# Column exponents of a Sinkhorn attention kept in five places of four heads, with a new order of work on every engine

## The chip, the cores and the metric

One Trainium2 chip, all 8 NeuronCores; each core runs the same program on its own 8 of the 64 images and writes its own part of the output. The time is that of the slowest core in device microseconds, as a median over runs. No core waits for another.

## What is computed

The reference, cut to what matters. `LN` is a layer norm without gain, `heads` splits 192 channels into 12 heads of 16.

```python
h = concat([cls, patchify(x) @ W + b, txt])       # 64 images, 1 + 196 + 77 = 274 tokens, 192 channels
hn = LN(h)
q, k, v = heads(hn @ Wq + bq), heads(hn @ Wk + bk), heads(hn @ Wv + bv)
scores = q @ k.T / sqrt(16)                       # 12 heads x 274 x 274
u = v_ = 0
for _ in range(3):                                # Sinkhorn in the log domain
    u  = log_mu - logsumexp(scores + u[:, None] + v_[None, :], axis=-1) + u
    v_ = log_mu - logsumexp(scores + u[:, None] + v_[None, :], axis=-2) + v_
attn = exp(scores + u[:, None] + v_[None, :]) * 274
y = heads_back(attn @ v) @ Wo + bo + hn
h = h + (ln_g * (y - mean(y)) / sqrt(var(y) + 1e-12) + ln_b)
h = h + gelu(LN(h) @ W0 + b0) @ W1 + b1           # W0, W1, b0, b1 scaled by mixing factors
```

## The kernel before

Scores of an image are 27 tiles of 128 x 274: for each group of four heads, eight tiles of 128 query (or key) rows and one that packs the last 18 rows of the four heads. They are computed three times. FIRST (`S0`): scores, a negated row maximum on the DVE (`max_tile`), an exponent on ScalarE that only keeps its row sums. The logs of these sums are split in three bf16 parts (`logs`), turned on TensorE (`turn_logs` "L"), copied out and put as further rows into `q_stack` by DMA. COLUMNS (`S1`): the same for columns with those rows in, and here the exponents are kept, in `G`; their logs ("M") go into `k_stack`. PLAN (`S2`): no maximum, exponents kept in `PL`. The remaining Sinkhorn steps are sums over kept exponents: `h4` (27 + 27 half matmuls over `PL`), `t4` (turn), `h5` (72 matmuls over `G`), `a_rows` (Ln and Exp on ScalarE), `t5`, `h6` (over `PL`), `t6`, then `context` 0 and 1, which multiply `G` by the weighted values `v_w` (eight heads, then four). `a_row` also goes through HBM (`store_rows`) and comes back spread over partitions (`spread_rows` to `a_spread`); the DVE multiplies the context by it.

Around this stand the embedding (`embed`, banks `E_0`, `E_1`), layer norms (statistics on the DVE, the power -1/2 on GpSimd in `rstd`), the turned tokens (`turn_hn`, `turn_h2`), `project` (`QK_0` to `QK_2`), whose results the DVE takes (`take_qk`) and GpSimd splits into bf16 parts (`split_left`), before `stack_parts` puts them into the stacks with 24 DMAs of SyncE (12 + 6 with part 0, 6 with part 1), `values`, `out_proj`, `ffn_up` 0 to 5 with a gelu each on ScalarE, `ffn_down` 0 to 2.

The order of work is written out by hand for each engine in its `one_pass(it)`: a pass works on images `it` to `it + 5` at once, and every engine runs its list in order. `PE_PASS` repeats TensorE's list, and `Schedule` counts from it which of four score banks and three work banks each job gets, and so what each semaphore must have reached. `G` and `PL` hold one image each. In `exp_tile` the first column exponent (tile 0) waits for `context` 0 of the image before, tile 18 for `context` 1. ScalarE ends a pass with `log_sums`, `a_rows`, then six gelus (their table is loaded in front of the first, the table with exp and log behind the last), and `copy_sums` 2 between the next first exponents. GpSimd's pass is `rstd` c, `split_left` 0 to 2, `rstd` f, `add_output_bias`, `rstd` b, `residuals`; in two early passes it ends with the mixing factors and the scaling of the FFN weights (`mix_factors`, `scale_up`, `scale_down`). SyncE's is in the diff.

## Time and profile before

| | |
|---|---|
| median of 3 runs | 625.75 us (625.5 to 625.78) |
| the profiled execution | 622.3 us; span of its slowest core 620.6 us (cores 605.1 to 620.6) |
| busy: TensorE, its weight loads, DVE, ScalarE, GpSimd | 513.5, 314.9, 368.5, 373.8, 129.2 us |
| mean granted TensorE clock by core | 0.847 (slowest core) to 0.878 (fastest) |
| DMA | 25.19 MB, 33852 packets, the data all by SyncE's queue |

Busy times are unions over the span of the slowest core; a matmul's record is longer than the interval at which matmuls follow each other. The granted clock has two levels, 0.5 (1.2 GHz) and 1 (2.4 GHz); a mean between them is a mixture.

### The profile page before, as it was taken

To read this page: it belongs to the slowest core of one execution; us is meant where nothing else is said; L and a number is where in the kernel's file an instruction comes from. 1 tells how busy PE (TensorE), PEld (TensorE's weight loads), DVE (VectorE), ACT (ScalarE), POOL (GpSimd) and SP (SyncE) were. 2 spreads that over 40 slices of the span, in tenths; PEclk is the share of its full clock that TensorE was granted. 3 is DMA by queue.
4 is the path that set the end of the run, shared out by engine and by line. 5 is a ranking of instruction groups with operands and counts; after the bars stand their busy time and mean duration, and the time that the engine had idled before them with its cause. 6 is when DMAs were issued, how large, how long until landed. Compare 5 with 4: busy or idle time off the path is not lost.

```text
span 620.6 us, 13438 instructions; the slowest of 8 cores (605.1 to 620.6 us)
## 1 busy us (share of the span) xinstructions
PE 513.5 (83%) x4800; PEld 314.9 (51%) x4800; DVE 368.5 (59%) x1263; ACT 373.8 (60%) x1460; POOL 129.2 (21%) x208
## 2 busy tenths in 40 slices
PE   4457259985999989998999789989998799869956
PEld 3435015542665556655656465645555245525646
DVE  5443667466856688567755687488547753762150
ACT  0112557756668677867675777686676676663312
POOL 3328639500040105010501041103100100011010
PEclk9777655799669999998799899995699569968978
DMA  7422130023002200221012201200111000000000
GB/s 173 108 78 52 36 90 6 6 62 90 3 5 59 73 27 6 73 60 39 6 51 64 57 5 45 72 18 3 38 54 42 2 3 26 18 3 15 29 0 28
DMA packets 33852, 25.19 MB, mean 41 GB/s; under 512 B 6449, under 2 KB 32314, under 8 KB 33786
## 3 DMA queue, kind: packets, MB, share of 16 engines
q1 hardware_dynamic: 33786, 24.34, 14.6%
q8 instruction: 38, 0.62, 0.4%
q14 instruction: 28, 0.23, 0.1%
HBM read 10.57 MB, written 2.81 MB: 22 GB/s over the span
## 4 chain that ended last, share of the span: by engine, by line
PE 48%; ACT 16%; SPq 10%; DVE 8%; DMA 7%; POOL 5%; issue 4%; ACTq 0%; DVEq 0%; POOLq 0%
PE score L685 10%; ACT G L1056 9%; PE sums_bank L700 7%; SPq L450 5%; PE work L849 5%; PE work L888 4%; DMA a_spread<-a_rows_dram 3%; PE work L873 3%; PE work L823 3%; ACT score L1056 3%; PE work L797 2%; PE sums_bank L710 2%; PE work L831 2%; POOL out_sb L560 2%; ACT PL L1056 2%
## 5 line engine op out<-in xcount | busy, mean ns | idle before, releaser
L1056 ACT ACTIVATE score<-score,neg_r 128x274 f32<-128x274 f32 x216 | 99.7, 463 | 108.3 <-DVE neg_r L1201 107.3
L685 PE MATMUL score<-k_stack,q_stack 96*128 96x274 bf16 (+1 forms) x384 | 99.6, 334 | 31.3 <-DMA k_stack<-qk_parts 19.1
L1056 ACT ACTIVATE G<-score,neg_c 128x274 f32<-128x274 f32 x216 | 102.2, 503 | 28.9 <-DVE neg_c L1201 16.6
L1201 DVE TENSOR_REDUCE neg_r<-score 128x1 f32<-128x274 f32 x216 | 85.5, 433 | 55.6 <-PE score L685 46.2
L1201 DVE TENSOR_REDUCE neg_c<-score 128x1 f32<-128x274 f32 x216 | 87.4, 438 | 21.1 <-PE score L685 13.9
L1056 ACT ACTIVATE PL<-score 128x274 f32<-128x274 f32 x216 | 82.8, 432 | 22.6 <-PE score L685 19.1
L685 PEld LDWEIGHTS score<-k_stack,q_stack 96*128 96x128 bf16 (+1 forms) x384 | 33.4, 104 | 84.2 <-ACT PL L1056 22.3
L685 PE MATMUL score<-q_stack,k_stack 99*128 99x274 bf16 x192 | 50.9, 316 | 25.5 <-ACT G L1056 20.8
L888 PE MATMUL work<-tok_w_sb,x_sb 128*128 128x192 f32 (+1 forms) x192 | 46.6, 409 | 16.6 <-DMA h_sb<-in_cls 9.1
L585 POOL TENSOR_TENSOR rstd_b<-mv_b,minus_half 128x3 f32<-128x3 f32 x8 | 7.1, 883 | 233.9 <-DVE mv_b L1356 233.9
L1056 ACT ACTIVATION_READ_ACCUMULATOR PL<-score 128x1 f32 x216 | 52.0, 241 | 0.0
L888 PEld LDWEIGHTS work<-tok_w_sb,x_sb 128*128 128x128 f32 (+1 forms) x192 | 39.4, 220 | 21.3 <-issue 12.3
L685 PEld LDWEIGHTS score<-q_stack,k_stack 99*128 99x128 bf16 x192 | 17.8, 100 | 59.2 <-ACT G L1056 45.4
L1056 ACT ACTIVATION_READ_ACCUMULATOR G<-score,neg_c 128x1 f32 x216 | 47.4, 220 | 0.0
L1056 ACT ACTIVATION_READ_ACCUMULATOR score<-score,neg_r 128x1 f32 x216 | 43.7, 202 | 0.0
L585 POOL TENSOR_TENSOR rstd_f<-mv_f,minus_half 128x3 f32<-128x3 f32 x8 | 7.1, 889 | 147.1 <-DVE mv_f L1356 147.1
L710 PE MATMUL sums_bank<-G,w_b 128*3 128x274 f32 x576 | 36.9, 394 | 0.0
L873 PE MATMUL work<-w_sb,gT 128*128 128x192 f32 x192 | 34.2, 329 | 0.6 <-issue 0.6
L700 PE MATMUL sums_bank<-PL,w_a_first 128*12 128x274 f32 x384 | 34.2, 443 | 0.3 <-DVE w_a_rest_first L1287 0.3
L873 PEld LDWEIGHTS work<-w_sb,gT 128*128 128x128 f32 x192 | 30.9, 190 | 1.4 <-ACT gT L1114 0.8
L1114 ACT ACTIVATE gT<-work,b_sb 128x274 f32<-128x274 f32 x48 | 22.0, 489 | 14.5 <-PE work L849 14.4
L700 PE MATMUL sums_bank<-PL,w_a_second 128*12 128x274 f32 x384 | 27.3, 395 | 0.0
(185 smaller groups left out, 925.7 us busy)
## 6 DMA issues: line engine op xcount, KB each, us to landing
x_sb<-in_x SPq DMA_DIRECT2D x8, 588.0 KB, 5.4
q_stack<-qk_parts SPq DMA_DIRECT2D x48, 72.0 KB, 2.7
k_stack<-qk_parts SPq DMA_DIRECT2D x48, 72.0 KB, 2.7
a_spread<-a_rows_dram SPq DMA_DIRECT2D x32, 68.5 KB
k_stack<-qk_parts SPq DMA_DIRECT2D x48, 36.0 KB, 2.1
q_stack<-qk_parts SPq DMA_DIRECT2D x48, 36.0 KB, 2.1
out_tokens<-out_sb SPq DMA_DIRECT2D x8, 192.0 KB
a_rows_dram<-a_row SPq DMA_DIRECT2D x8, 137.0 KB, 2.2
```

The lines of the kernel that those rows point to most:

```text
L450: sp.dma_start(stack[D * i:D * i + D, n % 2, heads, :], qk_parts[rows, part, b, :])\
L585: nc.gpsimd.tensor_tensor(out_[:], mv[:, :, 1], minus_half[:], ALU.pow)\
L685: last = nc.tensor.matmul(score[ring][:, 0:S], still[:, h, P * c:P * c + P], move[:, h, 0:S], start=True, stop=True)
L700: last = nc.tensor.matmul(sums_bank[32 * q:32 * q + H, 0:S], w, matrix[:, k, :], start=(k < 4), stop=(k >= TILES - 4))
L710: last = nc.tensor.matmul(sums_bank[32 * j:32 * j + GROUPS, 0:S], w_b[:, c, GROUPS * h:GROUPS * h + GROUPS], G[:, k, :], start=(g == 0 and ...
L823: last = nc.tensor.matmul(bank[0:ROWS[t], 0:E], ctxT[:, part, P * t:P * t + ROWS[t]], wo_sb[:, part, :], start=(part == 0), stop=(part == 1))
L849: last = nc.tensor.matmul(bank[:, 0:S], w0_part[w][:, half, P * c:P * c + P], h2T_part[t][:, half, :], start=(i == 0), stop=(i == len(PROD ...
L873: last = nc.tensor.matmul(bank[0:ROWS[t], 0:E], gT[:, c, P * t:P * t + ROWS[t]], w1_sb[:, c, :], start=(c == 0), stop=(c == HC - 1))
L888: last = nc.tensor.matmul(bank[0:rows, 0:E], x_sb[:, c, P * t:P * t + rows], tok_w_sb[:, c, :], start=(c == 0), stop=(c == KC - 1))
L1056: nc.scalar.activation(dst, score[ring][:, 0:S], ACT.Exp, accum_out=total[:, col:col + 1], **bias).then_inc(score_free[ring], 1)
L1114: nc.scalar.activation(gT[:, c, :], bank[:, 0:S], ACT.Gelu_apprx_tanh, bias=b0_sb[:, c:c + 1]).then_inc(freed(job, n), 1)
L1201: nc.vector.tensor_reduce((neg_r, neg_c)[phase][:, col:col + 1], tile[:, 0:S], op=ALU.max, axis=AX_X, negate=True).then_inc(max_ready[phas ...
```

## The change

`G` gets 45 tiles instead of 27: five places of nine tiles (four heads). Group g of image n lies in place (3 n + g) mod 5 (`g_tile`), and `exp_tile` waits, at the first tile of a group, for the `context` that read the group five back. The lists of all five engines are written anew. On TensorE `context` 0 stands behind nine column score tiles instead of in front of the third, `ffn_down` 0 to 2 stand ahead of it, all of `out_proj` stands among the column tiles, `ffn_up` 0 to 2 ahead of `h5`, `ffn_up` 3 ahead of `t5`. On ScalarE the first gelu stands ahead of `a_rows`. On GpSimd `split_left` 0 stands at the pass's end, ahead of the weight scaling, and the other two at its beginning. On SyncE all 24 stack DMAs follow each other, and `store_rows` stands behind the L logs and the load of x. The DVE's pass begins elsewhere in the cycle. There is one more pass ahead of the first image. The buffer for descriptors of software DMAs is cut to 1024 bytes; the kernel issues no such DMA.

```diff
+G_SLOTS = 5
...
+    ("S0", range(2, 4), 3), ("G", range(3, 4), 0), ("L", None, 2), ("G", range(4, 6), 0),
+    ("S0", range(4, 5), 3), ("S1", range(0, 2), 2), ("O", range(0, 1), 0), ("S1", range(2, 5), 2),
+    ("O", range(1, 2), 0), ("S1", range(5, 8), 2), ("O", range(2, 3), 0), ("S1", range(8, 9), 2),
+    ("C", range(0, 1), 1), ("S1", range(9, 13), 2), ("C", range(1, 2), 1), ("S1", range(13, 16), 2),
+    ("V", range(1, 2), 3), ("S1", range(16, 17), 2), ("W", range(0, 1), 1),
+    ("S1", range(17, 20), 2), ("W", range(1, 2), 1), ("S1", range(20, 21), 2),
+    ("V", range(2, 3), 3), ("S1", range(21, 25), 2), ("W", range(2, 3), 1),
+    ("S1", range(25, 27), 2), ("N", range(0, 1), 4), ("S0", range(5, 10), 3), ("N", range(1, 2), 4),
+    ("S0", range(10, 11), 3), ("M", None, 2), ("E", range(0, 1), 5), ("QK", range(0, 1), 4),
+    ("S2", range(0, 5), 2), ("QK", range(1, 2), 4), ("S2", range(5, 11), 2), ("QK", range(2, 3), 4),
+    ("S2", range(11, 15), 2), ("V", range(0, 1), 4), ("X", range(0, 1), 1),
+    ("S2", range(15, 19), 2), ("E", range(1, 2), 5), ("S2", range(19, 20), 2),
+    ("X", range(1, 2), 1), ("S2", range(20, 27), 2), ("S0", range(11, 13), 3),
+    ("G", range(0, 1), 1), ("S0", range(13, 20), 3), ("G", range(1, 2), 1),
+    ("S0", range(20, 23), 3), ("G", range(2, 3), 1), ("S0", range(23, 27), 3),
+    ("S0", range(0, 2), 4),
...
-AHEAD, BEHIND = 5, 0
+AHEAD, BEHIND = 6, 0
...
-        G = sb("G", [P, TILES, S])
+        G = sb("G", [P, 9 * G_SLOTS, S])
...
+        def g_tile(image, k):
+
+            g, i = divmod(k, 9)
+            return G[:, 9 * ((GROUPS * image + g) % G_SLOTS) + i, :]
...
@@ sync, one_pass @@
-                stack_parts(it + 3, 1)
-                store_rows(it + 1)
                 spread_rows(it + 1)
-                load_x(it + 5)
+                store_out(it)
                 store_logs("M", 1, it + 2, k_stack, M_ROW)
                 load_txt(it + 5)
                 stack_parts(it + 4, 0)
-                store_out(it)
+                stack_parts(it + 4, 1)
                 store_logs("L", 0, it + 3, q_stack, L_ROW)
+                load_x(it + 6)
+                store_rows(it + 2)
@@ gpsimd, one_pass @@
-                rstd("c", mv_c, rstd_c, it)
-                split_left(it + 3, 0)
                 split_left(it + 3, 1)
                 split_left(it + 3, 2)
+                add_output_bias(it)
                 rstd("f", mv_f, rstd_f, it + 4)
-                add_output_bias(it)
                 rstd("b", mv_b, rstd_b, it + 1)
                 residuals(it + 4)
+                rstd("c", mv_c, rstd_c, it + 1)
+                split_left(it + 4, 0)
                 if it + 4 == 1:
                     mix_factors()
@@ tensor, row_sum and context: G[:, k, :] becomes g_tile(n, k); one_pass as in PE_PASS, with h6, t6, h4, t4, h5, t5 in their places @@
...
+                ffn_up(it, 3)
+                t5(it + 1)
+                turn_logs("L", it + 2, 0)
+                ffn_up(it, 4)
                 ffn_up(it, 5)
                 h6(it + 1, 0)
...
@@ scalar, exp_tile @@
-                if phase == COLUMNS and image > 0 and k in (0, 2 * 9):
-                    job = "C_0" if k == 0 else "C_1"
-                    bank, before = schedule.job[job, image - 1]
-                    act.wait_ge(work_full[bank], before + 1)
+                if phase == COLUMNS and k % 9 == 0:
+                    last_in_slot = GROUPS * image + k // 9 - G_SLOTS
+                    if last_in_slot >= 0:
+                        reader, g = divmod(last_in_slot, GROUPS)
+                        bank, before = schedule.job["C_0" if 4 * g < NEAR else "C_1", reader]
+                        act.wait_ge(work_full[bank], before + 1)
@@ scalar, one_pass @@
+                for k in range(4):
+                    exp_tile(it + 2, FIRST, k)
+                copy_sums(it, 2)
                 exp_tile(it + 2, FIRST, 4)
                 for k in range(TILES):
                     exp_tile(it + 1, COLUMNS, k)
                 log_sums(it + 1, 1)
-                for k in range(5, 7):
-                    exp_tile(it + 2, FIRST, k)
+                exp_tile(it + 2, FIRST, 5)
                 split_hn(it + 3, 0)
+                exp_tile(it + 2, FIRST, 6)
                 split_hn(it + 3, 1)
                 for k in range(7, 11):
                     exp_tile(it + 2, FIRST, k)
-                for k in range(24):
+                for k in range(15):
                     exp_tile(it + 1, PLAN, k)
                 split_high("X_0", it, h2T_part[0][:, 0, :], h2T_high)
-                exp_tile(it + 1, PLAN, 24)
-                exp_tile(it + 2, FIRST, 11)
-                for k in range(25, TILES):
+                for k in range(15, 20):
                     exp_tile(it + 1, PLAN, k)
-                exp_tile(it + 2, FIRST, 12)
                 split_high("X_1", it, h2T_part[0][:, 1, :], h2T_high)
-                for k in range(13, 15):
+                for k in range(20, TILES):
+                    exp_tile(it + 1, PLAN, k)
+                for k in range(11, 18):
                     exp_tile(it + 2, FIRST, k)
                 copy_sums(it + 1, 0)
-                for k in range(15, TILES):
+                for k in range(18, TILES):
                     exp_tile(it + 2, FIRST, k)
                 log_sums(it + 2, 0)
+                gelu(it, 0)
                 a_rows(it + 1)
-                for k in range(6):
+                for k in range(1, 6):
                     gelu(it, k)
-                exp_tile(it + 3, FIRST, 0)
-                copy_sums(it + 1, 2)
-                for k in range(1, 4):
-                    exp_tile(it + 3, FIRST, k)
@@ vector, one_pass (the old order is in the kernel before) @@
+                take_qk(it + 3, 1)
+                normalise(it, h2_sb, y_sb, mv_c, rstd_c, "c", h2n_ready)
+                take_qk(it + 3, 2)
+                values(it + 3, 0)
+                h2_low(it, 0)
+                first_half_weights(it + 1, 0)
+                embed(it + 4, 1)
+                embed_statistics(it + 4)
+                h2_low(it, 1)
+                for k in range(11, 13):
+                    max_tile(it + 2, FIRST, k)
+                first_half_weights(it + 1, 1)
+                for k in range(13, 17):
+                    max_tile(it + 2, FIRST, k)
                 normalise(it + 4, h_sb, hn_sb, mv_f, rstd_f, "f", hn_ready)
+                for k in range(17, 22):
+                    max_tile(it + 2, FIRST, k)
+                t4(it + 1)
+                for k in range(22, TILES):
+                    max_tile(it + 2, FIRST, k)
+                logs(it + 2, 0)
+                for k in range(4):
+                    max_tile(it + 3, FIRST, k)
+                log_rows_out("L", it + 2, 0)
+                t5(it + 1)
+                max_tile(it + 3, FIRST, 4)
+                for k in range(2):
+                    max_tile(it + 2, COLUMNS, k)
+                ffn_out(it, 0)
+                for k in range(2, 5):
+                    max_tile(it + 2, COLUMNS, k)
+                t6(it + 1)
+                ffn_out(it, 1)
+                for k in range(5, 7):
+                    max_tile(it + 2, COLUMNS, k)
+                ffn_out(it, 2)
+                for k in range(7, 12):
                     max_tile(it + 2, COLUMNS, k)
                 context(it + 1, 0)
+                max_tile(it + 2, COLUMNS, 12)
                 context(it + 1, 1)
+                for k in range(13, 17):
                     max_tile(it + 2, COLUMNS, k)
                 values(it + 3, 1)
+                for k in range(17, 19):
+                    max_tile(it + 2, COLUMNS, k)
+                output_tokens(it + 1, 0)
+                for k in range(19, 22):
                     max_tile(it + 2, COLUMNS, k)
                 values(it + 3, 2)
+                for k in range(22, 24):
+                    max_tile(it + 2, COLUMNS, k)
+                output_tokens(it + 1, 1)
+                for k in range(24, TILES):
+                    max_tile(it + 2, COLUMNS, k)
+                output_tokens(it + 1, 2)
+                for k in range(5, 8):
                     max_tile(it + 3, FIRST, k)
                 logs(it + 2, 1)
                 hn_low(it + 4, 0)
+                max_tile(it + 3, FIRST, 8)
                 log_rows_out("M", it + 2, 1)
+                output_statistics(it + 1)
                 hn_low(it + 4, 1)
+                residual(it + 1)
                 for k in range(9, 11):
                     max_tile(it + 3, FIRST, k)
                 residual_add(it + 1)
+                kappa_weights(it + 2)
                 take_qk(it + 4, 0)
                 residual_statistics(it + 1)
                 embed(it + 5, 0)
@@ kernel @@
-    nc = bacc.Bacc("TRN2", target_bir_lowering=False, num_devices=CORES)
+    nc = bacc.Bacc("TRN2", target_bir_lowering=False, num_devices=CORES,
+                   dynamic_dma_scratch_size=1024)
```

## Rows read from the trace of the kernel before

**Rows 1.** Windows, first column exponent to the next: busy by engine, PEclk, DMA.
```profile
145.10:213.40 68.30, 60.80 (x534) 38.06 (x532) 44.48 (x154) 46.82 (x183) 10.33 (x15) 0.85 0.14 37
213.40:275.10 61.70, 56.27 (x602) 35.28 (x600) 44.73 (x156) 46.21 (x183) 10.35 (x15) 1.00 0.16 45
...
405.40:470.60 65.20, 62.03 (x577) 36.54 (x576) 41.86 (x143) 46.64 (x182) 9.51 (x14) 0.79 0.11 32
...
532.00:620.60 88.60, 68.06 (x705) 43.06 (x703) 34.33 (x128) 37.73 (x133) 6.71 (x8) 0.83 0.04 13
```

**Rows 2.** Windows by stage: clean A to E, then B, C, D of others.
```profile
192.50:213.40 20.90, 20.58 (x253) 12.76 (x252) 11.37 (x46) 13.74 (x41) 2.37 (x3) 1.00 0.19 51
213.40:228.10 14.70, 11.92 (x98) 7.15 (x97) 11.86 (x33) 12.90 (x54) 0.00 (x0) 1.00 0.21 61
228.10:235.50 7.40, 6.26 (x44) 4.53 (x41) 6.99 (x33) 4.19 (x19) 0.86 (x1) 1.00 0.01 3
235.50:248.50 13.00, 11.89 (x100) 7.45 (x102) 10.30 (x33) 11.23 (x57) 7.12 (x11) 1.00 0.03 6
248.50:254.10 5.60, 5.60 (x120) 3.34 (x108) 4.06 (x15) 4.12 (x17) 0.00 (x0) 1.00 0.33 88
...
340.80:357.80 17.00, 13.12 (x96) 8.07 (x95) 11.69 (x33) 13.04 (x54) 0.00 (x0) 0.84 0.21 52
...
419.40:427.80 8.40, 7.86 (x32) 4.15 (x31) 6.62 (x32) 4.24 (x18) 0.86 (x1) 0.50 0.02 5
427.80:443.40 15.60, 15.54 (x84) 8.77 (x87) 9.98 (x33) 11.73 (x60) 7.11 (x11) 0.50 0.01 2
```

**Rows 3.** Timeline of TensorE, start of B: start, us, what, idle before.
```profile
270.39 2.16 PE L873 MATMUL work<-w_sb,gT 128*128 128x192 f32 x12
272.48 2.06 PE L797 MATMUL work<-G,v_w 128*32 128x274 f32 x32
...
276.18 0.29 PE L685 MATMUL score<-q_stack,k_stack 99*128 99x274 bf16 x1 [0.18 <-ACT G L1056]
```

**Rows 4.** Chain of work, 192 to 330 us: start, us, what.
```profile
251.35 0.64 PE work L867 x48
...
262.23 1.78 PE work L849 x12
...
271.19 2.94 DMA a_rows_dram<-a_row
...
275.97 5.60 DMA a_spread<-a_rows_dram
```

**Rows 5.** Timeline of ScalarE at the turnover: table load and the gelus behind it.
```profile
198.69 1.28 ACT L1114 ACT_TABLE_LOAD   x1
199.99 1.25 ACT L1114 ACTIVATE gT<-work,b_sb 128x274 f32<-128x274 f32 x3
```

**Rows 6.** Timeline of SyncE's DMA queue: stack DMAs, six issues each.
```profile
71.15 3.68 SPq L450 DMA_DIRECT2D q_stack<-qk_parts  x6
...
266.56 4.52 SPq L450 DMA_DIRECT2D k_stack<-qk_parts  x6
```

**Rows 7.** Timeline of GpSimd: each scaling's first piece, the split behind it.
```profile
48.41 1.10 POOL L535 TENSOR_SCALAR pair<-alpha_sb 128x3 f32<-128x3 f32 x3
...
69.88 0.41 POOL L622 CAST qk_parts<-qk_left 128x274 bf16<-128x274 f32 x1
...
91.05 0.41 POOL L553 MEMSET out_sb<- 96x384 f32 x1
...
115.22 0.41 POOL L622 CAST qk_parts<-qk_left 128x274 bf16<-128x274 f32 x1
```

**Rows 8.** Timeline of TensorE: projections of two images, first column scores.
```profile
55.37 0.55 PE L908 MATMUL work<-hnT_high,wqk_high 96*128 96x274 f32 x2
...
85.55 0.86 PE L685 MATMUL score<-q_stack,k_stack 99*128 99x274 bf16 x3 [2.62 <-DMA q_stack<-log_rest]
...
107.10 0.55 PE L908 MATMUL work<-hnT_high,wqk_high 96*128 96x274 f32 x2
```

179 lines of the change are left out of this document (59 added, 120 removed).

## The prediction

> **What bounds the kernel now.** I read the intervals from one image's first column exponent to the next first (windows of the whole kernel, [rows 1]). Between images 2 and 7 they add up to 532.0 - 213.4 = 318.6 us, 63.7 each; of the two shown TensorE is busy for 56.3 and 62.0 us, ScalarE for 46.2 and 46.6. Then I cut one repeat by what the engines do [rows 2], from the first matmul of `h5`: A, the turnover (`h5`, `ffn_up`, `t5`, `h6`, `t6`, `ffn_down` 0, `context` 0), 20.9 us; B, the 27 column exponents, 14.0 to 17.0; C, up to the first plan exponent, 7.4 or more; D, the 27 plan exponents, 13.0 to 15.6; E, up to the next `h5`, 5.6 to 6.3. The clean repeat, all at the 2.4 GHz level, is 20.9 + 14.7 + 7.4 + 13.0 + 5.6 = 61.6.
>
> In A TensorE works for 20.58 of 20.90 us while ScalarE works for 13.7. In B it is the other way: ScalarE works 12.9 of 14.7 (27 tiles at 0.48), and TensorE's matmuls are spaced by it: each waits 0.18 us for the exponent that frees a score bank [rows 3], with 0.29 us booked as busy. Its busy share there overstates its work. So neither engine is full over a repeat; they take turns, because the first exponent of B may not overwrite `G` before `context` 0 of the image before has read it.
>
> Two more costs come and go. The row with B = 17.0 has the DVE in `context` waiting for `a_spread`: 5.60 us to land after the last of four issues, behind 2.94 us for `a_rows_dram` [rows 4], itself behind six stack DMAs of 4.5 us [rows 6]. And the granted clock falls to 0.50 (1.2 GHz) in several repeats, from the end of B on, where TensorE has just been thinly used: C 8.4 and D 15.6 at 0.50 against 7.4 and 13.0 at 1.00 [rows 2], 3.6 us, about 4 with E.
>
> **The change, part by part.**
> *Waits on `G`.* With five places, group g of image n overwrites what lies five groups back. Groups 0 and 1 reuse places of image n-2, long read; group 2 waits for `context` 0 of image n-1. So nine tiles may run ahead of `context` 0, eighteen ahead of nothing else. The matmuls, the exponents and their sizes stay.
>
> *A.* `ffn_up` 1 and 2 leave for E (1.78 us for a pair [rows 4]); `ffn_down` 0 (2.1), `t6` (under 0.9) and `context` 0 (2.4) now come behind the first score tiles of B [rows 3]. 20.9 - 1.8 - 2.1 - 0.8 - 2.4 = 13.8. Against that the new ScalarE order sets one gelu ahead of `a_rows`. The Ln and Exp of `a_rows` need the other table, so a repeat has four table loads instead of two: 14 more in all (seven images; the last has no `a_rows` behind it), 1.28 us each [rows 5], 18 us of ScalarE. They lie on the chain exponent, log, gelu table, gelu, log table, `a_row`, `t5`, then again gelu table, gelu 1, `ffn_up` 4. Laid beside TensorE's work (`h5` 4.6, four tiles 0.5, `ffn_up` 3 0.9) `a_row` comes some 1.3 us late and gelu 1 some 0.6: A = 13.8 + 1.9 = 15.7, and 15.5 taken, since the log turn fills a little.
>
> *A rule against the change.* The row shows the first gelus beginning at 199.99, right at the end of a 1.28 us load begun at 198.69 [rows 5]: nothing is added to a switch. The Trainium skill, "ScalarE: Activation LUTs", section "What ACT_TABLE_LOAD costs", gives a switch 1283 ns and some 1380 ns of drain, and its section "Table sets: the hidden batching unit" wants calls batched by set, which this order undoes. By that figure 14 more switches would cost 37 us of ScalarE, not 18; by the row the sum stands as above. This is a rival below.
>
> *B.* Its head is now TensorE's: `ffn_down` 0 and 1 (2.1 each), `ffn_down` 2 (0.9, [rows 4]), `t6` 0.8, `context` 0 2.4 and nine tiles at about 0.12: 9.4 us, in which ScalarE gets nine tiles (4.3 us). Then 18 tiles at 0.47 = 8.4, less what overlaps: 17.7. Last work to finish: ScalarE. `a_spread` should no longer be waited for: `store_rows` no longer stands behind six stack DMAs (4.5 us), but behind the load of x, which shares the wire. Its cost between 0 and 3 us, as the 2.94 of [rows 4] shows what sharing with stacks does; `context` is wanted some 4 us later than before, so I take 0.
>
> *C and D.* C is a latency chain (Ln, five small DVE steps, turn, two DMAs), less work in it (`out_proj` 1, 2 gone to B): 7.2. On the DVE `residual` now stands ahead of two max tiles that the first plan exponent is queued behind, so I take off no more. D keeps `project`, `values` 0, both `turn_h2`, `embed` 1: 12.9.
>
> *E.* Two `ffn_up` in (1.8), `ffn_down` 2 out (0.9), `normalise` of the coming image moved in on the DVE (0.9, part hidden): 5.6 + 0.9 + 0.6 = 7.1.
>
> Sum: 15.5 + 17.7 + 7.2 + 12.9 + 7.1 = 60.4 against 61.6. Rounded up for small handoffs that such a reckoning misses, 61 for the three repeats with all loads, 60 and 58.5 for the two that embed or project nothing new: 301.5 for images 2 to 7, if TensorE stayed at 2.4 GHz. The end of B and C are still thin, B's head is dense; I take 6 us for clock falls (one and a half of them): 307.5 against 318.6, **-11.1**.
>
> *SP queue.* All 24 stack DMAs now run in one piece, 24 x 0.62 = 14.9 us, from the last plan score; the L logs are queued behind them. They are wanted 8.2 + 9.0 = 17.2 us after that, so 2 us of slack: nothing. `store_out` ahead of the M logs is issued long before: nothing.
>
> *The start.* Here the new GpSimd order costs. `split_left` 0 of the coming image now stands ahead of the mixing and scaling of the FFN weights, and `split_left` 1, 2 and `rstd_f` behind it. For image 1 the scaling (48.41 to 69.8, 21.4 us) must wait for `project` 0 (55.37 on TensorE [rows 8]), whose input is taken by 57.5 and split by 58.6: it ends at 80.0 instead of 69.8 [rows 7]. The 18 stack DMAs that go out at 71.15 [rows 6] go out at 81.3, and the first column score of image 0, behind them and the L logs, moves from 85.55 [rows 8] to about 95.7. Next time it is worse: the second scaling (91.05 to 115.2, 24.2 us [rows 7]) ran beside image 0's columns. Now it waits for `project` 0 of image 2, 107.10 [rows 8] + 10, less up to 3 for a faster B: 114 to 117. It then ends at 141 to 144; two splits and `rstd_f` of image 3 add 3.2; and the DVE's `normalise` of image 3 stands in the middle of image 1's row maxima, so DVE, ScalarE and TensorE all stop until 144 to 147. Then 4 us to `h5` and 11.5 to image 1's first column exponent (no gelus yet): 160 to 162.5, against 145.1. The interval after it was 68.3 [rows 1], much of it at 1.2 GHz; with the new order 60 to 62. Image 2 begins at 220 to 224.5 instead of 213.4: +6.6 to +11; **+8** taken.
>
> *The tail*, 88.6 us from image 7's first column exponent [rows 1]: B +2.5, `ffn_up` 3 not waiting for the gelu table -0.8, `ffn_down` filling the waits around `t6` -1.2, D -0.5: **0**.
>
> Span 620.6 + 8 - 11.1 + 0 = 617.5. The profiled execution is 622.3 outside its span; the median of the runs is 625.75, 5.15 above the span. 617.5 + 5.15 = **622.6**.
>
> **The rivals.**
> *Clock falls as often as now* (slower). For: the falls follow thin stretches, and after B's first 10 us TensorE has some 8 us of work in 12. At 3.3 us per repeat, 301.5 + 16.5 = 318.0, nothing is gained, and the start remains with +8 to +11: 620.6 - 0.6 + 9 = 629.0, or 634. It decides from (318.6 - 8.0 - 301.5) / 5 = 1.8 us of clock loss per repeat up.
> *Clock stays up.* Against: the end of B as above. For: the dense head. 301.5 + 8: span 611.5, 616.7.
> *The start is not hit*, because the scaling's wait is hidden: -11.1 alone, 614.7. For: the interval 145.1 to 213.4 has 68.3 - 60 us in it to give. Against: the queue's order is fixed.
> *Table switches cost more than their load.* If each of the 14 further switches held the next ACTIVATE back once more by as long as the load itself, all on the chain to `a_row` and `ffn_up` 4: 14 x 1.28 = 18 us, 640.5. Against: the 0.01 us between load and gelu [rows 5]. For: a switch back to Ln right behind a gelu stands nowhere in the trace. The Trainium skill's page "ScalarE: Activation LUTs" (section "What ACT_TABLE_LOAD costs") would have it so, with 19 us from its own figure.
>
> **How the numbers follow.** Chances: forecast 0.40 (its own range 616 to 629), clock falls stay 0.27, clock up 0.20, start not hit 0.06, switches 0.07. Faster by over 0.2% (about what a measurement of this kernel can tell from no change; under 624.5): 0.27 of the first, 0.20 and 0.06: 0.53. Slower (over 627): 0.05 + 0.27 + 0.07 = 0.39. Within: 0.08. The range has to reach both the clock cases and the start's bounds: 610 to 637.
>
> **What would show it.** `h5` of image 0 near 149 instead of 127.7, with the DVE waiting for `rstd_f` from GpSimd for 10 us or more; A at 15.5 and B at 17.7 with ScalarE's longest idle in B's head; no wait of the DVE for `a_spread` from image 2 on; 30 table loads of 1.28 us; fewer slices with a clock under 1. Wrong would be: repeats of 63 us or more at full clock (then a handoff I take as hidden is not), or a start within 4 us of the old one.

## The result, and the profile after

The changed kernel takes 668.36 us (median; 667.43 to 673.45), the kernel before 625.76 in the same session: a ratio of 1.068, 95% interval 1.064 to 1.073. It is 6.8% slower, where 622.6 was predicted. The profiled execution has a span of 667.3 us against 620.6, 46.7 more. In some executions of each kernel the cores of one half of the chip show a lower granted clock and take some per cent longer; medians here are over all executions, ratios and intervals leave those out.

The page of the changed kernel has the busy time of each engine and the row of the granted clock:

```profile
PE 515.4 (77%) x4800; PEld 320.8 (48%) x4800; DVE 365.7 (55%) x1263; ACT 401.5 (60%) x1481; POOL 129.9 (19%) x208
...
PEclk9686655886887899798988987888689777968778
```

TensorE has no new work (4800 matmuls before and after); ScalarE has 21 more instructions (1481; 1460 before), and all 21 are table loads (38; 17 before). The intervals between first column exponents, windows of the whole kernel, columns as in [rows 1]:

```profile
0.00:103.50 103.50, 41.73 (x202) 29.95 (x202) 41.35 (x120) 20.36 (x78) 42.03 (x92) 0.70 0.29 77
103.50:173.30 69.80, 49.70 (x406) 25.98 (x405) 34.12 (x117) 39.82 (x173) 26.11 (x30) 0.71 0.13 37
173.30:239.00 65.70, 58.04 (x521) 35.70 (x514) 43.54 (x154) 50.40 (x187) 10.52 (x15) 0.87 0.14 39
239.00:569.60 330.60, 293.16 (x2917) 181.90 (x2916) 209.23 (x741) 249.13 (x913) 44.54 (x63) 0.87 0.12 33
569.60:667.30 97.70, 72.80 (x767) 47.24 (x765) 37.43 (x135) 41.77 (x136) 6.66 (x8) 0.80 0.04 12
```

Against [rows 1] (image 2 at 213.4, images 2 to 7 in 318.6, tail 88.6) the 46.7 us are +25.6 in the start, +12.0 in the middle and +9.1 in the tail. I had forecast +8, -11.1 and 0. Now one repeat by stage, A to E, as in [rows 2]:

```profile
286.90:307.10 20.20, 16.62 (x177) 9.76 (x177) 5.93 (x25) 15.65 (x36) 0.00 (x0) 0.83 0.27 76
307.10:324.60 17.50, 17.01 (x222) 11.03 (x220) 13.97 (x43) 13.35 (x55) 0.00 (x0) 1.00 0.09 28
324.60:331.60 7.00, 5.45 (x33) 3.73 (x33) 6.75 (x32) 3.96 (x18) 0.99 (x1) 1.00 0.02 4
331.60:346.40 14.80, 13.14 (x92) 8.26 (x92) 11.68 (x41) 11.30 (x59) 9.53 (x14) 0.88 0.02 5
346.40:353.50 7.10, 6.92 (x86) 4.51 (x88) 5.91 (x21) 6.22 (x25) 0.00 (x0) 1.00 0.31 85
```

B 17.5, C 7.0 and E 7.1 came as worked out (17.7, 7.2, 7.1). A was to be 15.5 and is 20.2. What fills it stands in ScalarE's timeline of that stretch:

```profile
290.04 1.28 ACT L1129 ACT_TABLE_LOAD   x1
291.34 0.49 ACT L1129 ACTIVATE gT<-work,b_sb 128x274 f32<-128x274 f32 x1
291.85 1.28 ACT L1088 ACT_TABLE_LOAD   x1
293.14 0.49 ACT L1088 ACTIVATE ln_row<-sums_bank,row_pad 128x274 f32<-128x274 f32 x1
293.65 1.28 ACT L1092 ACT_TABLE_LOAD   x1
294.94 0.43 ACT L1092 ACTIVATE a_row<-ln_row 128x274 f32<-128x274 f32 x1
295.39 1.28 ACT L1129 ACT_TABLE_LOAD   x1
296.69 1.25 ACT L1129 ACTIVATE gT<-work,b_sb 128x274 f32<-128x274 f32 x3
...
301.50 1.28 ACT L1132 ACT_TABLE_LOAD   x1
```

and TensorE's beside it:

```profile
292.56 0.41 PE L856 MATMUL work<-h2T_low,w_high 96*128 96x274 f32 x2
295.43 0.61 PE L726 MATMUL sums_bank<-pick_row,a_row 128*128 128x12 f32 x4 [2.46 <-ACT a_row L1092]
297.32 0.27 PE L815 MATMUL work<-ident_bf,log_parts 128*9 128x128 bf16 x1 [1.10 <-ACT gT L1129]
...
298.93 0.66 PE L856 MATMUL work<-h2T_low,w_high 96*128 96x274 f32 x2
```

A repeat has five table loads, not four: Ln and Exp of `a_rows` each bring their own. `t5` waits 2.46 us for `a_row`, then the turn of the L logs waits 1.10 for the work bank that gelu 1 reads, and from there the clock is at its 1.2 GHz level (the pair of matmuls takes 0.66 instead of 0.41). It fell in A in all five repeats of each of the 8 cores; in the kernel before, in none.

The start begins with TensorE's `embed` and `project` 0 of image 1, which in the kernel before stood at 24.01 and 55.37:

```profile
29.71 4.21 PE L895 MATMUL work<-tok_w_sb,x_sb 128*128 128x192 f32 x12 [7.62 <-DMA x_sb<-in_x]
...
61.78 0.55 PE L915 MATMUL work<-hnT_high,wqk_high 96*128 96x274 f32 x2
```

GpSimd's timeline:

```profile
63.99 0.41 POOL L628 CAST qk_parts<-qk_left 128x274 bf16<-128x274 f32 x1 [17.06 <-DVE qk_left L1515]
...
125.60 0.41 POOL L628 CAST qk_parts<-qk_left 128x274 bf16<-128x274 f32 x1 [31.75 <-DVE qk_left L1515]
...
126.74 0.41 POOL L559 MEMSET out_sb<- 96x384 f32 x1
...
153.09 0.88 POOL L591 TENSOR_TENSOR rstd_f<-mv_f,minus_half 128x3 f32<-128x3 f32 x1
```

and DVE's:

```profile
89.80 0.94 DVE L1426 TENSOR_SCALAR hn_sb<-h_sb,mv_f,rstd_f 128x192 f32<-128x192 f32 x3 [17.64 <-POOL rstd_f L591]
154.00 0.94 DVE L1426 TENSOR_SCALAR hn_sb<-h_sb,mv_f,rstd_f 128x192 f32<-128x192 f32 x3 [15.61 <-POOL rstd_f L591]
```

The scalings wait for `project` 0 of the coming image and everything behind them waits for the scalings, as forecast; the DVE stands still for `rstd_f` twice. But `project` 0 of image 1, which I had taken at its old time, is itself 6.4 us late: x of image 1 is issued at 21.64 (18.31 before), and `embed` waits for it. `h5` of image 0 starts at 158.5 (127.7 before; 149 forecast).

### The profile page after: what moved, and what is told of

It is laid out like the page before. It is cut to its first block, busy times and chain, and to the rows that moved or that the text cites. A ratio compares the mean times of both kernels' runs of the same rounds, so it can differ in the third digit from the quotient of the medians.

```text
span 667.3 us, 13478 instructions; the slowest of 8 cores (656.9 to 667.3 us)
## 1 busy us (share of the span) xinstructions
PE 515.4 (77%) x4800; PEld 320.8 (48%) x4800; DVE 365.7 (55%) x1263; ACT 401.5 (60%) x1481; POOL 129.9 (19%) x208
## 3 DMA queue, kind: packets, MB, share of 16 engines
q1 hardware_dynamic: 33786, 24.34, 13.1%
## 4 chain that ended last, share of the span: by engine, by line
PE 47%; ACT 18%; DVE 13%; POOL 8%; SPq 5%; issue 5%; DMA 2%; ACTq 0%; DVEq 0%; POOLq 0%
PE sums_bank L706 9%; PE score L691 7%; ACT G L1071 6%; PE work L856 6%; PE work L880 5%; PE work L804 5%; PE work L895 4%; POOL out_sb L566 4%; PE sums_bank L716 3%; ACT L1129 2%; SPq L456 2%; DVE neg_r L1215 2%; ACT PL L1071 2%; ACT score L1071 2%; DMA x_sb<-in_x 2%
## 5 line engine op out<-in xcount | busy, mean ns | idle before, releaser
L691 PE MATMUL score<-k_stack,q_stack 96*128 96x274 bf16 (+1 forms) x384 | 96.4, 327 | 65.2 <-ACT score L1071 44.2
L1215 DVE TENSOR_REDUCE neg_c<-score 128x1 f32<-128x274 f32 x216 | 85.7, 435 | 27.0 <-PE score L691 24.1
L895 PE MATMUL work<-tok_w_sb,x_sb 128*128 128x192 f32 (+1 forms) x192 | 51.8, 442 | 18.7 <-DMA h_sb<-in_cls 9.8
L895 PEld LDWEIGHTS work<-tok_w_sb,x_sb 128*128 128x128 f32 (+1 forms) x192 | 42.7, 236 | 23.9 <-issue 9.9
L691 PE MATMUL score<-q_stack,k_stack 99*128 99x274 bf16 x192 | 46.6, 302 | 8.4 <-ACT G L1071 3.4
L1071 ACT ACTIVATION_READ_ACCUMULATOR PL<-score 128x1 f32 x216 | 49.8, 231 | 0.0
L1071 ACT ACTIVATION_READ_ACCUMULATOR G<-score,neg_c 128x1 f32 x216 | 45.0, 208 | 0.0
L706 PE MATMUL sums_bank<-PL,w_a_second 128*12 128x274 f32 x384 | 37.2, 507 | 0.7 <-DVE w_a_rest_second L1327 0.7
L1129 ACT ACTIVATE gT<-work,b_sb 128x274 f32<-128x274 f32 x48 | 22.0, 489 | 21.6 <-PE work L856 21.4
L691 PEld LDWEIGHTS score<-q_stack,k_stack 99*128 99x128 bf16 x192 | 16.9, 99 | 33.2 <-ACT G L1071 18.0
L706 PE MATMUL sums_bank<-PL,w_a_first 128*12 128x274 f32 x384 | 32.3, 427 | 0.0
L880 PEld LDWEIGHTS work<-w_sb,gT 128*128 128x128 f32 x192 | 30.9, 190 | 1.5 <-ACT gT L1129 0.8
L856 PE MATMUL work<-h2T_high,w_high 96*128 96x274 f32 x96 | 28.4, 386 | 2.8 <-ACT gT L1129 1.7
```

The source lines that it names most:

```text
L691: last = nc.tensor.matmul(score[ring][:, 0:S], still[:, h, P * c:P * c + P], move[:, h, 0:S], start=True, stop=True)
L706: last = nc.tensor.matmul(sums_bank[32 * q:32 * q + H, 0:S], w, matrix[:, k, :], start=(k < 4), stop=(k >= TILES - 4))
L856: last = nc.tensor.matmul(bank[:, 0:S], w0_part[w][:, half, P * c:P * c + P], h2T_part[t][:, half, :], start=(i == 0), stop=(i == len(PROD ...
L880: last = nc.tensor.matmul(bank[0:ROWS[t], 0:E], gT[:, c, P * t:P * t + ROWS[t]], w1_sb[:, c, :], start=(c == 0), stop=(c == HC - 1))
L895: last = nc.tensor.matmul(bank[0:rows, 0:E], x_sb[:, c, P * t:P * t + rows], tok_w_sb[:, c, :], start=(c == 0), stop=(c == KC - 1))
L1071: nc.scalar.activation(dst, score[ring][:, 0:S], ACT.Exp, accum_out=total[:, col:col + 1], **bias).then_inc(score_free[ring], 1)
```

## The experiments

Theory: the loss is the ScalarE order of `a_rows` and gelu 0 (table loads) plus the place of the scaling on GpSimd; the five places are harmless.

**One table load less** (`e1_one_load_less`).

```diff
                 gelu(it, 0)
+                if live(it) and live(it + 1):
+                    act.preload_act_table_set("natural_log_exp_and_others")
                 a_rows(it + 1)
```

> The changed kernel with one line more: the table that holds both log and exponential is loaded ahead of the two operations of `a_rows`, so a repeat has four table loads instead of five. Theory 1 (the table loads on the chain to `a_row`, `t5`, `ffn_up` 4 and `h6` set the turnover): `a_row` comes 1.28 us earlier in each of seven repeats, 7 x 1.28 = 9 us, a little more if TensorE's shorter wait keeps its clock up: 655 to 660 us. Theory 2 (the loads run beside TensorE's work, and the repeats are long because of thin stretches in B to D and the clock there): 667 to 669 us.

Measured: 657.95 us, 10.4 less than the changed kernel, as expected (7 x 1.28 = 9.0 of it are the loads themselves). The second load in front of Exp is gone.

**`a_rows` ahead of gelu 0 again** (`e2_arows_first`).

```diff
-                gelu(it, 0)
                 a_rows(it + 1)
+                gelu(it, 0)
...
-                ffn_up(it, 3)
                 t5(it + 1)
+                ffn_up(it, 3)
```

> The changed kernel with `a_rows` ahead of the first gelu again on ScalarE, and `t5` ahead of `ffn_up` 3 on TensorE: two table loads in a repeat. Theory 1: `a_row` 3 us earlier, `h6` about 4 us earlier, and 1 to 2 us more if TensorE stays at the 2.4 GHz level through `ffn_up` 4, 5 and `h6`: A falls from 20 to 14.5 to 16 us, over seven repeats 28 to 40 us, 628 to 640 us. Theory 2: A shortens by at most 1 us and B to E stay long: 660 us or more.

Measured: 648.84, 19.5 less. Right in kind, but less than the 28 us or more expected: A fell to 16.9 us in the mean, not to 14.5 to 16, because the clock still falls in it (at full clock it is 15.0).

**Scaling ahead of the split** (`e3_scaling_first`).

```diff
+                if it + 4 == 1: mix_factors(); scale_up(0)
+                if it + 4 == 2: scale_up(1); scale_down()
                 rstd("c", mv_c, rstd_c, it + 1)
                 split_left(it + 4, 0)
-                if it + 4 == 1: mix_factors(); scale_up(0)
-                if it + 4 == 2: scale_up(1); scale_down()
```

> The changed kernel with the mixing and scaling of the FFN weights ahead of `rstd` c and `split_left` 0 again on GpSimd. Theory 3 (two scalings behind `split_left` 0 and ahead of `rstd_f` stop the DVE and with it all engines in the start): the first column exponent of image 0 comes 10 to 16 us earlier, the first `h5` near 137 instead of 158: 18 to 24 us less, 644 to 650 us. Rival (the start is late because the first loads land later): 664 us or more.

Measured: 636.74, 31.6 less, more than expected; image 2 begins at 209.3 instead of 239.0, so 29.7 of it lie in the start.

**Both** (`e4_both`): the edits of `e2_arows_first` and `e3_scaling_first` together, nothing else.

> Both of these together. If theories 1 and 3 are two independent causes: 668 less the sum of both gains, 605 to 618 us, faster than the kernel before. If something else holds the repeats (theory 2): 640 us or more.

Measured: 617.92 (617.49 to 618.98), at the upper end of the 605 to 618 expected; ratio to the kernel before 0.986 (0.982 to 0.990). 19.5 + 31.6 = 51.1 and 50.4 measured: the two add up. This is 1.4% faster than the kernel before. Yet its middle takes 319.9 us, no less than before (318.6); the gain lies in the start (image 2 at 200.1 instead of 213.4), and the tail still costs 8.7 more.

For the middle I cut every repeat of every run as in [rows 2]; the table has the means of five repeats, from `h5` of image 1 to `h5` of image 6, on the slowest core of the profiled execution (e10: its fastest core, 7):

| run | A | B | C | D | E | repeat | time, us |
|---|---|---|---|---|---|---|---|
| before | 20.9 | 15.1 | 8.6 | 13.3 | 5.8 | 63.8 | 625.8 |
| after | 19.7 | 17.5 | 7.0 | 14.8 | 7.1 | 66.2 | 668.4 |
| e1 | 18.3 | 17.5 | 7.0 | 15.2 | 7.1 | 65.2 | 658.0 |
| e2 | 16.9 | 17.5 | 7.1 | 14.6 | 7.1 | 63.2 | 648.8 |
| e3 | 19.7 | 17.5 | 7.0 | 14.2 | 7.1 | 65.5 | 636.7 |
| e4 | 17.2 | 17.5 | 7.1 | 15.2 | 7.1 | 64.0 | 617.9 |
| e5, places alone | 19.8 | 15.4 | 8.1 | 14.9 | 5.6 | 63.8 | 625.4 |
| e6 | 28.3 | 14.6 | 8.0 | 14.8 | 5.7 | 71.3 | 680.2 |
| e7 | 20.9 | 14.7 | 9.1 | 13.6 | 5.7 | 64.0 | 642.0 |
| e8 | 16.6 | 17.5 | 9.0 | 16.5 | 7.2 | 66.7 | 642.7 |
| e9 | 17.1 | 17.5 | 8.3 | 12.4 | 7.6 | 62.9 | 614.9 |
| e10 | 17.6 | 19.0 | 8.6 | 15.2 | 7.1 | 67.4 | 654.5 |
| e11 | 15.1 | 17.5 | 8.2 | 12.5 | 7.1 | 60.4 | 601.9 |
| e12 | 20.9 | 14.0 | 10.2 | 15.5 | 5.7 | 66.4 | 639.6 |

In e4 single A's are 15.1, 16.6, 18.0 and 18.1, where my forecast had 15.5. A's windows with 16.6 and 18.1 have a granted clock of 0.90 and 0.81; of the 40 A's of all cores, 12 are at full clock. TensorE's timeline of e4 has two waits ahead of the fall (the clean A has the same two, and no fall):

```profile
446.23 0.61 PE L726 MATMUL sums_bank<-pick_row,a_row 128*128 128x12 f32 x4 [0.50 <-ACT a_row L1092]
...
448.12 0.50 PE L856 MATMUL work<-h2T_high,w_high 96*128 96x274 f32 x2 [1.10 <-ACT gT L1129]
...
450.66 0.66 PE L856 MATMUL work<-h2T_low,w_high 96*128 96x274 f32 x2
```

In C TensorE is idle longest, waiting for the M logs:

```profile
482.16 3.07 PE L691 MATMUL score<-k_stack,q_stack 102*128 102x274 bf16 x8 [3.28 <-DMA k_stack<-log_rest]
```

**The places alone** (`e5_places_alone`): the kernel before with `g_tile`, its three waits and the smaller DMA scratch, every order the old one.

```diff
-        G = sb("G", [P, TILES, S])
+        G = sb("G", [P, 9 * G_SLOTS, S])
...
-                if phase == COLUMNS and image > 0 and k in (0, 2 * 9):
+                if phase == COLUMNS and k % 9 == 0:
```

> The kernel before, with its own order on every engine, and only G kept in five places of four heads (and the smaller DMA scratch size of the changed kernel). Theory T1 (the five places are a permission that only a new order can use; the old order never asks for a tile earlier than its buffer is free): 625.8 us, within 0.3% of the kernel before, image 2's first column exponent within 2 us of 213.4. Rival T2 (the second and third place's waits themselves, or the larger buffer, cost something or shift the start): 3 us or more slower, and the loads of the start later, as in the changed kernel (embedding of image 1 at 29.7 instead of 24.0).

Measured: 625.37 (621.51 to 632.36) beside 627.94 for the kernel before, ratio 0.993 (0.988 to 0.998). Image 2 begins at 215.3. The places cost nothing. A is 1.1 us shorter (the first exponent no longer waits for `context` 0), and D, more often at the lower clock, 1.5 longer; the repeat is the same 63.8.

**gelu 0 first, in the old order** (`e6_before_gelu_first`).

```diff
-                a_rows(it + 1)
-                for k in range(6):
+                gelu(it, 0)
+                a_rows(it + 1)
+                for k in range(1, 6):
```

> The kernel before with one edit on ScalarE: the first gelu ahead of the Ln and Exp of a_rows instead of behind them. T1 (the table loads and the wait for a_row are what that order costs in any kernel): five table loads a repeat instead of two, 21 more of 1.28 us, 3.8 us a repeat, nearly all of it on the path from the last score to t5 and gelu 1: 14 to 27 us slower, 640 to 653. Rival T3 (the loads are hidden beside TensorE's work, and the changed kernel lost its time only because its t5 and log turn stand elsewhere): under 5 us slower, at most 631.

Measured: 680.19, ratio 1.079 (1.076 to 1.083): some 50 us for one swapped call, nearly twice my upper bound of 27. The table has it in A, +7.4 us a repeat. TensorE's timeline:

```profile
352.61 1.03 PE L719 MATMUL sums_bank<-pick_row,a_row 128*128 128x12 f32 x4 [4.51 <-ACT a_row L1077]
...
354.92 0.66 PE L849 MATMUL work<-h2T_low,w_high 96*128 96x274 f32 x2
```

4.51 us idle for `a_row`, and behind it `ffn_up` at 1.2 GHz. Each load is again 1.28 us, the next ACTIVATE 0.01 to 0.02 behind its end.

**The new GpSimd order, in the old kernel** (`e7_before_scaling_last`).

```diff
 @@ GpSimd, one_pass @@
-                rstd("c", mv_c, rstd_c, it)
-                split_left(it + 3, 0)
                 split_left(it + 3, 1)
...
                 residuals(it + 4)
+                rstd("c", mv_c, rstd_c, it + 1)
+                split_left(it + 4, 0)
                 if it + 4 == 1:
                     mix_factors()
```

> The kernel before with one edit on GpSimd: its list in the changed kernel's order, so that the mixing and scaling of the FFN weights stands behind the split of block 0 of the coming image and ahead of the splits 1 and 2 and of rstd_f. T1 (this alone delays the start): the first scaling ends 15 us later or more, DVE's normalise waits for rstd_f for 15 us and more twice, image 2's first column exponent at 235 to 245 instead of 213.4, 20 to 30 us slower: 646 to 656; no repeat after image 2 changes by more than a clock fall. Rival (my prediction's own sum): the start costs +8, 633 to 636. Rival T4 (the place of block 0's split in the order of TensorE matters, which is the old one here): within 5 us of the kernel before.

Measured: 641.99, ratio 1.022 (1.017 to 1.026), some 14 us: between the expectation (20 to 30) and the rival (8 to 10). First column exponents of images 0, 1, 2 come at 95.9, 161.3 and 229.4. The first is my prediction's 95.7, by the path that it gave: here x is not late. The second is also my prediction's (160 to 162.5), but by luck. I had the DVE stopped for `rstd_f` ahead of `h5` of image 0; here, with the old DVE order, that `h5` starts at 135.3, and the longest wait behind it is TensorE's for the stack DMAs that follow the second scaling:

```profile
149.85 0.41 PE L685 MATMUL score<-k_stack,q_stack 96*128 96x274 bf16 x1 [6.99 <-DMA k_stack<-qk_parts]
```

The third is +16.0 where I had +8, as the interval behind the second stayed at 68.1 and did not drop to 60 to 62.

**Two `out_proj` moved from B to C** (`e8_out_proj_in_c`, on e4).

```diff
 @@ TensorE @@
                 score_tile(it + 2, COLUMNS, 19)
-                out_proj(it + 1, 1)
...
                 score_tile(it + 2, COLUMNS, 24)
-                out_proj(it + 1, 2)
...
                 turn_logs("M", it + 2, 1)
+                out_proj(it + 1, 1)
+                out_proj(it + 1, 2)
```

On the DVE `output_tokens` 1 and 2 go behind `log_rows_out` of M, and `residual` behind the maxima 9 and 10.

> The kernel of run e4_both (617.9) with the second and third out_proj moved out of the column stage B, where TensorE is the bound (16.7 of 17.5 us busy), into the latency chain C, where TensorE waits 3.3 us for the log DMAs; on the DVE the two outputs are taken behind the log rows and the two row maxima that ScalarE is queued behind stand ahead of residual. T1: 0.8 + 0.8 us leave B (17.5 to about 16), C stays at 7.1 to 7.6, seven repeats: 7 to 11 us faster than e4_both, 607 to 611. Rival (ScalarE's chain sets B, or the later statistics hold up h2 and so D): B or D takes it back, 616 to 620. Rival (the clock): more work in C keeps it from falling, and D shrinks by a further 1 to 2 us a repeat: under 607.

Measured: 642.69, ratio 1.022 (1.020 to 1.025), 25 us slower than e4; every expectation missed. B stays at 17.5 although 1.7 us of TensorE's work left it. ScalarE waits four times in B, ahead of exponents 2, 5, 9 and 13 (counted from 0), for 1.03, 1.36, 1.52 and 0.24 us in e4 and for the same times, to 0.01, in e8. Behind them it runs without a pause, and the `out_proj` stood there. And the moved work runs at 1.2 GHz, then makes the DVE late, on which ScalarE waits. D grew too, to 16.5, at a lower clock (0.72 in three of the five). TensorE, DVE and ScalarE in C:

```profile
496.26 3.04 PE L830 MATMUL work<-wo_sb,ctxT 128*128 128x192 f32 x8
```
```profile
499.34 0.34 DVE L1378 TENSOR_TENSOR y_sb<-work,hn_bo 18x192 f32<-18x192 f32 x1 [1.04 <-PE work L830]
```
```profile
501.57 0.47 ACT L1068 ACTIVATE score<-score,neg_r 128x274 f32<-128x274 f32 x1 [4.93 <-DVE neg_r L1212]
```

**Rebalanced** (`e10_rebalanced`, on e8): `ffn_down` 1 and 2 behind column scores 16 and 22, the two maxima first in C, both turns of h2 four score tiles later.

```diff
-                ffn_down(it, 1)
-                ffn_down(it, 2)
                 context(it + 1, 0)
...
                 out_proj(it + 1, 0)
+                ffn_down(it, 1)
...
                 score_tile(it + 2, COLUMNS, 22)
+                ffn_down(it, 2)
...
                 score_tile(it + 2, PLAN, 18)
+                turn_h2(it + 1, 0)
```

> The kernel of run e8_out_proj_in_c mended by what its trace shows: B is a head bound by TensorE (ffn_down 0 to 2, t6, context 0) and then 20 exponents at 0.48 us, and out_proj 1 and 2 were taken from behind the head. Now ffn_down 1 and 2 go back behind the head (behind column scores 16 and 22), which shortens it by 3.1 us; the two row maxima stand ahead of the outputs and statistics in C; the two turns of h2 stand four score tiles later in D. T7 (B is head plus exponents, C the log DMAs, D the chain of statistics to turn_h2): B 15 to 16, C 6.8 to 7.3, D 13 to 16, repeats 62 to 63.5 with the clock as it is: 605 to 617. Rival T6 (TensorE's clock takes back what the order gains): mean repeat 64 or more, 618 to 628.

Measured: 654.46, ratio 1.040 (1.033 to 1.047). Also wrong. On core 7 B grew to 19.0 (mean), C was 8.6 and D 15.2. ScalarE's waits in B were 1.03, 1.10, 0.99 and 0.24 us: taking two `ffn_down` out of the head shortened them by 0.8, not by 3.1. And a new one of 1.83 came ahead of exponent 17, where `ffn_down` 1 now stands next to `out_proj` 0. TensorE and ScalarE on core 7:

```profile
423.09 2.11 PE L879 MATMUL work<-w_sb,gT 128*128 128x192 f32 x12
```
```profile
425.96 0.49 ACT L1066 ACTIVATE G<-score,neg_c 128x274 f32<-128x274 f32 x1 [1.83 <-DVE neg_c L1210]
```

Three edits were made at once; what C and D owe to the other two I did not take apart.

**Filler for TensorE in C** (`e9_filler_in_c`, on e4). The filler's results are overwritten unread; the output is the reference's computation.

```diff
+            def filler(n):
+                for k in range(20): # weights w_a[1] or w_a_rest[1], as in h6
+                    nc.tensor.matmul(sums_bank[32 * q:32 * q + H, 0:S], w, PL[:, k, :], ...)
...
                 turn_logs("M", it + 2, 1)
+                filler(it + 1)
```

> The kernel of run e4_both with 20 matmuls of h6's kind (PL against w_a_second, 0.126 us each at 2.4 GHz, results thrown away) put on TensorE right behind the turn of the M logs, where it waits 3.3 us for the log DMAs. They add 2.5 us of work at 2.4 GHz, 5 at 1.2. In e4_both the repeats 1 to 5 average 64.0 us, and the same stages at their clean values 15.1 + 17.5 + 7.0 + 13 + 7.1 = 59.7. T5 (the clock falls because TensorE stands idle at the end of B and in C): it stays at 2.4 GHz in C, D and the next A, the mean repeat drops to 60 to 62, 10 to 20 us faster than 617.9: 598 to 608. Rival T6 (the falls have another cause than this idle time, or the work brings them on sooner): the granted clock in D is what it was, C grows by up to 2 us a repeat, D stays: 618 to 632.

Measured: 614.9, ratio 0.981 (0.976 to 0.987), 3 us less than e4, though TensorE does more; both expected totals missed. Mean clock by core 0.863 to 0.870 (e4: 0.831 to 0.851). D went from 15.2 to 12.4, as T5 says (over all 8 cores from 14.3 to 12.4, with 24 of 40 D's at full clock instead of 10). C grew by 1.2: at full clock it takes 8.0 instead of 7.1, and in four of the five repeats of this core the clock is down for part of it. A did not change (17.1), against T5. Part of D's gain only moves to C: a D at full clock takes 13.1 behind a C of 7.2 in the changed kernel, and 12.0 to 12.3 behind one of 8.0 to 9.7 here. C and D together went from 22.3 to 20.7. C and D of one repeat:

```profile
345.50:354.80 9.30, 8.53 (x74) 5.13 (x74) 8.57 (x36) 4.10 (x19) 2.32 (x3) 0.82 0.02 5
354.80:366.80 12.00, 11.42 (x93) 7.40 (x91) 9.98 (x36) 11.02 (x57) 8.23 (x13) 1.00 0.02 6
```

**Filler in A and C** (`e11_filler_a_and_c`, on e4): 14 in C, and 8 with `w_a[0]` between `t5` and `ffn_up` 3, where TensorE waited 1.10 us.

```diff
                 t5(it + 1)
+                filler_a(it + 1, 8)
                 ffn_up(it, 3)
...
                 turn_logs("M", it + 2, 1)
+                filler(it + 1, 14)
```

> The kernel of run e4_both with thrown-away matmuls at two places: 14 behind the turn of the M logs in C (20 in run e9_filler_in_c, where they made C longer by up to 2.5 us when they ran at 1.2 GHz), and 8 of the same kind in A, between t5 and ffn_up 3, where TensorE waits 1.10 us for gelu 1 and where the clock falls next in most repeats (A 18.1 or 16.6 with the fall, 15.1 without). T5 carried to A (the short waits in A bring the clock down there): A at 15.1 in most repeats instead of a mean of 17.2, C 7.1 to 8, D 12 to 12.5: mean repeat 59.5 to 61.5, 603 to 611. Rival T8 (the fall in A isn't due to these 1.10 us; it goes with what lies before): A as before at 16.6 to 18.1, 611 to 616. Rival (the filler makes it fall earlier, or delays ffn_up 3): over 616.

Measured: 601.91 (600.95 to 602.47) beside 628.18 for the kernel before (619.11 to 629.77). That is just under the 603 to 611 expected. No interval was formed for this pair, but all four executions lie over 16 us below all seven of the kernel before; the medians are 4.2% apart, and 601.91 is 2.8% under the fastest of the seven. The stages A to D of a repeat:

```profile
307.80:322.80 15.00, 14.34 (x193) 8.36 (x193) 5.80 (x25) 11.53 (x32) 0.00 (x0) 1.00 0.38 99
322.80:340.30 17.50, 17.09 (x222) 11.09 (x220) 13.97 (x43) 13.35 (x56) 0.00 (x0) 1.00 0.12 35
340.30:349.50 9.20, 8.36 (x62) 5.24 (x62) 8.52 (x36) 4.17 (x20) 2.61 (x4) 0.81 0.02 5
349.50:361.50 12.00, 11.42 (x93) 7.43 (x91) 10.00 (x36) 11.04 (x57) 7.93 (x12) 1.00 0.03 7
```

and in A the filler and what follows, all at full clock:

```profile
313.92 1.10 PE L792 MATMUL sums_bank<-PL,w_a_first 128*12 128x274 f32 x16
315.18 0.49 PE L876 MATMUL work<-h2T_high,w_high 96*128 96x274 f32 x2 [0.16 <-ACT gT L1151]
...
317.86 0.41 PE L876 MATMUL work<-h2T_low,w_high 96*128 96x274 f32 x2
```

A is 15.0 to 15.1 at full clock in every repeat of all 8 cores (in e9 in 5 of 40), instead of a mean of 17.1, and images 2 to 7 take 301.3 us on the slowest core. Against e9 the kernel gains 13 us (614.9 to 601.9). The filler in C is also six matmuls shorter, but C differs by 0.1 us a repeat and A by 2.1, so nearly all of it is the eight matmuls in A.

**Filler in the old order** (`e12_before_filler`): 14 behind the first `project`.

```diff
                 embed(it + 5, 0)
                 project(it + 4, 0)
+                filler(it + 1, 14)
```

> The kernel before with 14 thrown-away matmuls of h6's kind (0.126 us each at 2.4 GHz, 1.8 us) behind the first project of C, ahead of the first plan score. It asks whether what the filler did to the new order (D 12.4 instead of 15.2) holds in the old one, whose C is less idle (TensorE has out_proj 1 and 2 there). T5: D drops from a mean of 13.3 to 14.9 to 12 to 12.5, C grows by 0 to 1.8; total from 5 us faster to 3 slower: 621 to 629. Rival T6 (in the old order the clock falls for another cause): D as before, C longer by 1.8 in each repeat, 8 to 13 us slower: 634 to 639.

Measured: 639.56, 11 us slower than the kernel before in that session. T5's range missed; the rival (634 to 639, C longer by 1.8, D much as it was) is about right. C and D of one repeat, then TensorE's timeline around the start of the filler:

```profile
299.90:311.00 11.10, 9.96 (x71) 6.98 (x69) 9.86 (x44) 4.18 (x19) 3.70 (x5) 0.85 0.02 5
311.00:327.50 16.50, 15.81 (x100) 10.16 (x102) 6.71 (x21) 11.61 (x57) 4.42 (x8) 0.69 0.02 5
```
```profile
304.06 3.87 PE L898 MATMUL work<-tok_w_sb,x_sb 128*128 128x192 f32 x12 [0.66 <-DVE hnT_low L1475]
...
308.62 1.11 PE L775 MATMUL sums_bank<-PL,w_a_second 128*12 128x274 f32 x16
```

The clock is down for `embed` (3.87 us; 2.19 in a repeat of the kernel before at full clock) and up again for the filler. What the filler costs does not hang on that: on the fastest core (614.3 us) C is at full clock and takes 9.4 us, where it took 7.4. TensorE has work there in the old order, and the filler adds 2 us to a chain. Over all 8 cores C grows by 1.9 us a repeat and D shrinks by 0.5 (13.6 to 13.1), together 1.4 more. Why D still falls in half of the repeats is open.

## Why the prediction was wrong

The prediction missed by 45.8 us. Against its sum the start is 17.6 longer, the middle 23.1 and the tail 9.1; from that go 4.1, as the median lies 1.1 above the profiled span and I had added 5.15. The two steps that failed most are A, by its table loads and its clock, and the time of `project` 0 in the start.

- **A = 15.5: failed**, and for two reasons. I worked with four table loads a repeat where there are five; with one taken away (e1) the kernel is 10.4 us faster. And I let gelu 1 be late by 0.6 and took the log turn as filling: it needs gelu 1's bank, so it waits as well (1.10 us). The waits were 2.46 and 1.10 us instead of 1.3 and 0.6, and the clock fell behind them, for which the sum of A had nothing. Of the 4.6 us between 15.1 and 19.7 one load is 1.4 (e1), the rest of that order 1.4 more (e2), and the clock at least 1.8 (16.9 in e2, 15.1 in e11). The size 15.5 is that of an order with two loads at full clock (15.1 in e4, e11), which the changed kernel does not have.
- **B 17.7, C 7.2, E 7.1: right** (17.5, 7.0, 7.1). B's make-up, a head by TensorE and then 18 exponents of ScalarE, fits the waits of e8 and e10: work behind the head costs nothing while ScalarE has scores in hand (the `out_proj` of e8), and 1.83 us where 2.9 us of it come in one piece (e10). **D 12.9** is near what it takes at full clock without a filler (13.1 in 10 of 11 such D's of the changed kernel, over all cores) and 14.8 in the mean.
- **Clock falls at 6 us: failed.** The rival had 3.3 us a repeat and 318.0 for images 2 to 7; e4, whose order has none of the extra loads, took 319.9 (310.1 to 319.9 over the cores). With the fillers of e11 images 2 to 7 take 301.3, beside my 301.5 for an undisturbed clock, but that is in part luck: there C is 1.0 longer than in my sum, and A, B and D are shorter by 0.4, 0.2 and 0.4, in an order of ScalarE that is not the changed kernel's.
- **The rival on costlier table switches** fails: 1.28 us and at most 0.02 behind it, at a Ln behind a gelu too. What was off was the number of loads, 38 in all where I had 30. The Trainium skill, "ScalarE: Activation LUTs", section "Table sets: the hidden batching unit", counts one load for Ln followed by Exp, as one set holds both. Here it was two, at 291.85 and 293.65, until e1 loaded that set by hand; the measurement decides.
- **The start, +8: failed, +25.6.** The queue on GpSimd works as forecast: both scalings last as long as I had them (21.4 and 24.0 us), and `normalise` of image 3 stops DVE, ScalarE and TensorE until 154. The step that failed is the one ahead of it. I took `project` 0 of image 1 at its old 55.37; it came at 61.78, as its x landed 5.7 us later (29.71 against 24.01). So the first column exponent came at 103.5 instead of 95.7, and `rstd_f` of image 3 at 154.0 instead of 144 to 147. Behind it two more terms were too small: `h5` of image 0 to image 1's first column exponent took 14.8 us (11.5 in the sum), and the interval after that 65.7 (60 to 62). Why x lands later is open. On the profiled core `embed` of image 1 stands between 24.7 and 30.9 in the runs with the new order, the smaller scratch size alone leaves it at 25.6 (e5), and e3 gains its 31.6 us with x as late as in the changed kernel (30.85).
- **The tail, 0: failed, +9.1.** Read from the trace only, and no run tests it: B is 17.8 against 14.0 (+3.8; I had +2.5), `h5` to `h6` 11.6 against 9.7, and `h6` to the end 44.9 against 41.7. It is much the same without the extra loads (+8.7 in e4), so they are not its cause. In TensorE's timeline of the tail `ffn_down` 1 and 2 now stand ahead of `context` 0:

```profile
629.64 2.22 PE L880 MATMUL work<-w_sb,gT 128*128 128x192 f32 x12
...
632.53 2.05 PE L804 MATMUL work<-G,v_w 128*32 128x274 f32 x32
```

- **`a_spread` no longer waited for: right**; the wait (12.4 us in all before) is gone from the view of waits. **Places of `G` free of cost: right** (e5).
